# A cross-attention, convolution and expert kernel: splits of the expert weights moved in time, two shared experts summed in PSUM, a projection reordered by token block, one more expert turned round

**Profiler page.** One profiled execution on the slowest core, in us unless ns is written; L12 is line 12 of the kernel. 1 busy time (PEld: TensorE's weight loads), 2 busy tenths in 40 slices (PEclk: granted clock), 3 DMA queues, 4 the chain that ended last, 5 costly groups with the idle time before them and its releaser, 6 DMA issues.

```text
span 814.7 us, 14974 instructions
## 1 busy us (share of the span) xinstructions
PE 799.7 (98%) x5710; PEld 477.5 (59%) x5710; DVE 674.0 (83%) x1084; ACT 498.8 (61%) x748; POOL 104.7 (13%) x120
## 2 busy tenths in 40 slices
PE   8999999999999999999999999999999999999997
PEld 7544444444444444444444444457777776878976
DVE  5988888888888878887888787579898988978984
ACT  4856656665666566656655665251666765876863
POOL 0313343334323321100000000000000000000000
PEclk9999999999999999999999999999999999999999
DMA  9998989889998878988888785330839787885810
GB/s 373 263 317 267 288 271 260 263 237 280 272 303 277 268 259 263 248 266 272 272 251 257 225 238 148 88 164 2 316 122 388 271 322 289 312 310 186 334 54 27
DMA packets 124137, 200.01 MB, mean 245 GB/s; under 512 B 106802, under 2 KB 107314, under 8 KB 109108
## 3 DMA queue, kind: packets, MB, share of 16 engines
q1 hardware_dynamic: 123652, 198.54, 75.1%
q10 hardware_dynamic: 432, 0.79, 0.3%
HBM read 173.09 MB, written 0.52 MB: 213 GB/s over the span
## 4 chain that ended last, share of the span: by engine, by line
PE 91%; DVE 4%; ACT 2%; DMA 2%; issue 1%; SPq 0%; DVEq 0%; ACTq 0%
PE ps L1262 30%; PE ps L1234 29%; PE ps L1424 15%; PE ps L1468 5%; PE ps L1451 2%; DMA pTl<-pl 1%; PE ps L1191 1%; ACT wh L624 1%; PE ps L1551 1%; PE ps L1311 1%; PE ps L1459 1%; PE ps L1401 1%; PE ps L1519 1%; PE ps L1297 0%; PE ps L1299 0%
## 5 line engine op out<-in xcount | busy, mean ns | idle before, releaser
L1262 PE MATMUL ps<-cNh,pTh 128*128 128x512 f16 x392 | 148.6, 379 | 1.2 <-DMA pTl<-pl 1.2
L1262 PE MATMUL ps<-cNh,pTl 128*128 128x512 f16 x392 | 148.6, 379 | 0.0
L1262 PE MATMUL ps<-cNl,pTh 128*128 128x512 f16 x392 | 148.6, 379 | 0.0
L534 ACT ACTIVATE alpha<-dm 128x1 f32<-128x1 f32 x56 | 11.4, 203 | 186.3 <-DVE dm L805 186.3
L793 DVE TENSOR_TENSOR cNl<-rawN,cNh 128x1024 f16<-128x1024 f32 x112 | 123.2, 1102 | 0.0
L810 DVE TENSOR_TENSOR pl<-prob,ph 128x896 f16<-128x896 f32 x56 | 61.2, 1093 | 70.5 <-ACT prob L540 70.5
L912 DVE SCALAR_TENSOR_TENSOR wl<-wraw,wh 128x2048 f16<-128x2048 f32 (+1 forms) x53 | 118.6, 2243 | 0.3 <-DVE comb L1069 0.3
L788 DVE TENSOR_TENSOR cTl<-rawT,cTh 128x896 f16<-128x896 f32 x112 | 117.3, 1089 | 0.1
L624 ACT ACTIVATE wh<-wraw 128x2048 f16<-128x2048 f32 x52 | 98.8, 1904 | 11.4 <-PE ps L1262 9.9
L525 ACT ACTIVATE cNh<-rawN 128x1024 f16<-128x1024 f32 x112 | 99.7, 941 | 0.4 <-PE ps L1262 0.4
L521 ACT ACTIVATE cTh<-rawT 128x896 f16<-128x896 f32 x112 | 99.6, 944 | 0.0
(11 more groups left out here) (248 smaller groups left out, 1276.3 us busy)
## 6 DMA issues: line engine op xcount, KB each, us to landing
wraw<-wexp_dram SPq DMA_DIRECT2D x60, 1024.0 KB, 6.0
rawT<-ctx_t_dram SPq DMA_DIRECT2D x28, 1792.0 KB, 7.4
rawN<-ctx_nat_dram SPq DMA_DIRECT2D x28, 1792.0 KB, 11.8
land<-wmats_dram SPq DMA_DIRECT2D x8, 512.0 KB, 12.8
wts<-wmats_dram SPq DMA_DIRECT2D x1, 1024.0 KB, 8.1
pTh<-ph SPq DMA_TRANSPOSE x56, 3.7
pTl<-pl SPq DMA_TRANSPOSE x56, 3.1
wts<-wmats_dram ACTq DMA_DIRECT2D x1, 512.0 KB, 6.9
```

Of the source, the lines that this page charges most:

```text
L1262: last = mm(psO[:, b, :], p[:, t, b * P:(b + 1) * P], k[:, par, t], start=(t == 0 and p is pTh and k is cNh), stop=(t == KT - 1 and p is pTl))
```

**Starting point.**

| what | value |
|---|---|
| time, median of 3 runs | 815.19 us (814.94 to 816.96) |
| the profiled execution, its own time | 816.47 us |
| its span | 814.7 us |
| TensorE busy | 799.7 us (98%) |
| VectorE, ScalarE busy | 674.0 us (83%), 498.8 us (61%) |
| granted TensorE clock, mean of the span | 0.998 |
| 500 to 580 us (end of attention, projections, norms): TensorE busy | 20.00, 19.42, 18.96 and 18.87 of 20 us each |
| 580 to 815 us (experts): TensorE idle | 2.64 us in 620 to 660, 0.84 in 700 to 740, 0.57 in 740 to 780, 4.94 in 780 to 815, none elsewhere |
| chain of waits, second projection of one hidden block | 102 rows, not turned: 0.65 us; 86 rows, turned: 0.46 us |
| chain of waits, one group of three matmuls of the W2 projection | 0.65 us |
| chain of waits, rows turned back by transposes | 86 rows: 8 in 0.45 us |

**Computes.**

```python
x = x + attn(q=ln(x) @ Wq.T + bq, k=ctx @ Wk.T, v=ctx @ Wv.T + bv) @ Wo.T + bo       # softmax over 25,088 keys
z = ln(x);  x = x + z @ W1 + causal_depthwise_conv(z, table, 21 taps) @ W2 + bias
z = ln(x);  x = x + sum(ffn(z, shared_i) for i in range(2)) \
              + sum(combine[:, e] * ffn(z, e) for e in range(8))                        # top 2 of 8 experts
ffn(z, e) = (silu(z @ w1[e].T) * (z @ w3[e].T)) @ w2[e].T                               # hidden width 1024
```

**Change tried.**

- The first four pieces of expert 0 are loaded and split while the last attention windows still run (before: after the last one); pieces 0 and 1 of expert 1 are split on ScalarE ahead of the taps' end, and on VectorE the half splits around the last norm go; the landing buffers rotate with an offset of four, and expert 0's slab pairs lie in the tile wh, expert 1's in wl.
- SPLITS is a new table: 5, 10, 2, 10, 2, 10, 2 splits in experts 0 to 6 (before 7, 9, 5, 8, 6, 8, 3), with two each behind blocks 6 and 7 of experts 1, 3 and 5.
- Expert 1 accumulates on expert 0's sum in PSUM, and one combine serves both.
- The projection with W2 closes token block 0 one group of three matmuls earlier: its last group comes ahead of the last two of block 1.
- The 102-row expert is turned round too. Two routing steps come one block earlier, and the squares of the projection weights come one window later.

```diff
...
 PAIRS = 4
-FIRST = 17
+FIRST = 19
 TAPS = 21
...
 WIDE_AT = SEQ.index(ND)
-SPLITS = {0: {1: [(0, 5), (1, 0)], 3: [(1, 1)], 4: [(1, 2)], 5: [(1, 3)], 7: [(1, 4)]},
-          1: {1: [(1, 5)], 2: [(2, 0)], 3: [(2, 1)], 4: [(2, 2)], 5: [(2, 3)], 6: [(2, 4), (2, 5)], 7: [(3, 0)]},
-          2: {2: [(3, 1)], 3: [(3, 2)], 4: [(3, 3)], 5: [(3, 4)], 7: [(3, 5)]},
-          3: {1: [(4, 0)], 2: [(4, 1)], 3: [(4, 2), (4, 3)], 4: [(4, 4), (4, 5)], 6: [(5, 0)]},
-          4: {0: [(5, 1)], 3: [(5, 2)], 4: [(5, 3)], 5: [(5, 4)], 6: [(5, 5)], 7: [(6, 0)]},
-          5: {0: [(6, 1)], 2: [(6, 2)], 3: [(6, 3)], 4: [(6, 4)], 5: [(6, 5), (7, 0)], 7: [(7, 1)]},
-          6: {0: [(7, 2)], 2: [(7, 3)], 7: [(7, 4)]},
+SPLITS = {0: {1: [(1, 1)], 3: [(1, 2)], 4: [(1, 3)], 6: [(1, 4)], 7: [(1, 5)]},
+          1: {0: [(2, 0)], 1: [(2, 1)], 2: [(2, 2)], 3: [(2, 3)], 5: [(2, 4)], 6: [(2, 5), (3, 0)], 7: [(3, 1), (3, 2)]},
+          2: {4: [(3, 3)], 7: [(3, 4)]},
+          3: {0: [(3, 5)], 1: [(4, 0)], 2: [(4, 1)], 3: [(4, 2)], 4: [(4, 3)], 5: [(4, 4)], 6: [(4, 5), (5, 0)],
+              7: [(5, 1), (5, 2)]},
+          4: {4: [(5, 3)], 7: [(5, 4)]},
+          5: {0: [(5, 5)], 1: [(6, 0)], 2: [(6, 1)], 3: [(6, 2)], 4: [(6, 3)], 5: [(6, 4)], 6: [(6, 5), (7, 0)],
+              7: [(7, 1), (7, 2)]},
+          6: {4: [(7, 3)], 7: [(7, 4)]},
           7: {0: [(7, 5)], 2: [(8, 0)], 3: [(8, 1)], 4: [(8, 2)], 5: [(8, 3)], 6: [(8, 4)], 7: [(8, 5)]},
...
           9: {4: [(9, 5)]}}
+EARLY = 8
 SC = 1.0 / math.sqrt(D)
...
+        def lands(n):
+            return (n, 0) if n < 4 else ((n - 4) % PIECES, (n - 4) // PIECES + ((n - 4) % PIECES < 4))
...
             if n < 2 * PIECES:
-                return wh[:, n // PIECES, n % PIECES], wl[:, n // PIECES, n % PIECES]
+                pair = (wh, wl)[n // PIECES]
+                return pair[:, 0, n % PIECES], pair[:, 1, n % PIECES]
             if n == 2 * PIECES:
...
-        turned_out = [e for e in gathers if tokens[e] <= 3 * P // 4 or tokens[e] > P]
+        turned_out = [e for e in gathers if tokens[e] != P]
         out_of = {e: n for n, e in enumerate(turned_out)}
...
                     load_n(n + 1, 1 - par)
+                if n == NG - 1:
+                    split_t(NG)
+                    load_piece(0, 0)
+                    load_piece(0, 1)
+                turn(n, 0)
                 if square is not None:
                     load_square(square)
-                turn(n, 0)
+            def load_piece(expert, n):
+                at = lands(n)[0]
+                k = n % PIECES
+                sp.dma_start(landing[at], wexp[expert, :, k * PIECE:(k + 1) * PIECE]).then_inc(s_wraw[at], 16)
...
                     sp.dma_start(x1[:], tok_view(x)).then_inc(s_again, 16)
-                window(n, n % 2, more_t=(n < NG - 2), more_n=(n < NG - 1), square=n // 2 if n < FIRST and n % 2 == 1 else None)
+                window(n, n % 2, more_t=(n < NG - 2), more_n=(n < NG - 1), square=n // 2 if n < FIRST - 2 and n % 2 == 1 else None)
+            split_n(NG - 1)
+            load_piece(0, 2)
+            load_piece(0, 3)
             turn(NG - 1, 1)
-            def load_piece(expert, k):
-                sp.dma_start(landing[k], wexp[expert, :, k * PIECE:(k + 1) * PIECE]).then_inc(s_wraw[k], 16)
-            split_t(NG)
-            split_n(NG)
-            for k in range(4):
-                load_piece(0, k)
-            sp.wait_ge(s_xpl, 2)
-            sp.wait_ge(s_htl, DC)
-            load_piece(0, 4)
-            sp.wait_ge(s_norm, 3 * TB)
-            load_piece(0, 5)
-            for k in range(PIECES):
-                sp.wait_ge(s_wlo, k + 1)
-                load_piece(1, k)
+            for n in range(4, 2 * PIECES):
+                if n < 8:
+                    sp.wait_ge(s_wlo, n - 3)
+                elif n == 8:
+                    sp.wait_ge(s_xpl, 2)
+                    sp.wait_ge(s_htl, DC)
+                elif n == 9:
+                    sp.wait_ge(s_norm, 3 * TB)
+                else:
+                    sp.wait_ge(s_wlo, n - PIECES + 1)
+                load_piece(n // PIECES, n)
             sp.wait_ge(s_order, 1)
...
                 for k in range(PIECES):
-                    sp.wait_ge(s_wlo, PIECES * e - PIECES + k + 1)
-                    load_piece(routed + NS, k)
+                    sp.wait_ge(s_wlo, PIECES * e + k - PIECES + 1)
+                    load_piece(routed + NS, PIECES * e + k)
             for h in range(2):
...
             for n in range(1, FIRST):
-                window(n, n % 2, square=n - 1)
+                window(n, n % 2, square=n - 2 if 1 < n < FIRST - 1 else None)
             with act.Fori(FIRST // 2, (NG - 4) // 2) as i:
...
                     act.wait_ge(s_H if j < 4 else s_h2, HB * f + (4 if j == 4 else HB))
-                act.wait_ge(s_wraw[k], 16 * e + 16)
-                nc.scalar.activation(slab(n)[0], landing[k], ACT.Copy, scale=WSC).then_inc(s_whi, 1)
+                at, uses = lands(n)
+                act.wait_ge(s_wraw[at], 16 * uses + 16)
+                nc.scalar.activation(slab(n)[0], landing[at], ACT.Copy, scale=WSC).then_inc(s_whi, 1)
+            act.wait_ge(s_loN, 4 * NG)
+            for k in range(4):
+                split_hi(0, k)
             act.wait_ge(s_PV, 2 * NG)
-            split_hi(0, 0)
             for h in range(2):
...
                 nc.scalar.activation(t1h[:, 2 * h:2 * h + 2], cols(0)[:, 2 * h:2 * h + 2], ACT.Copy).then_inc(s_eva, 1)
-            split_hi(0, 1)
-            split_hi(0, 2)
+            split_hi(0, 4)
             for c in range(DC):
...
                                      scale=1.0 / WSC).then_inc(s_zh, 1)
-            split_hi(0, 3)
+            split_hi(0, 5)
             root(2)
...
             nc.scalar.activation(xph[:, 0:2, TAPS - 1:], xpad[:, 0:2, TAPS - 1:], ACT.Copy).then_inc(s_xph, 1)
+            split_hi(1, 0)
+            split_hi(1, 1)
             act.wait_ge(s_pe, 15)
...
                 nc.scalar.activation(xTh[:, 2 * h:2 * h + 2], cols(6)[:, 2 * h:2 * h + 2], ACT.Copy).then_inc(s_xh, 1)
-            split_hi(0, 4)
-            split_hi(0, 5)
...
                     for f, k in SPLITS.get(ahead, {}).get(at, []):
-                        if f > 0:
+                        if PIECES * f + k >= EARLY:
                             split_hi(f, k)
...
             for n in range(1, FIRST):
-                window(n, n % 2, square=n - 1, first=(n == 1))
+                window(n, n % 2, square=n - 2 if 1 < n < FIRST - 1 else None, first=(n == 1))
             with dve.Fori(FIRST // 2, (NG - 4) // 2) as i:
...
             accumulate(NG - 2, 0, 1)
-            for b in range(TB):
-                accumulate(NG - 1, 1, b, final=True)
...
                 hi, lo = slab(n)
-                last = V.scalar_tensor_tensor(lo[:, a:b], landing[k][:, a:b], WSC, hi[:, a:b], ALU.mult, ALU.subtract)
+                last = V.scalar_tensor_tensor(lo[:, a:b], landing[lands(n)[0]][:, a:b], WSC, hi[:, a:b], ALU.mult, ALU.subtract)
                 if b == PIECE:
...
+            for b in range(TB):
+                split_lo(0, b)
+                accumulate(NG - 1, 1, b, final=True)
             dve.wait_ge(s_PV, 2 * NG)
...
                                 ALU.subtract).then_inc(s_ev, 1)
-            for k in range(2):
+            for k in range(2, 4):
                 split_lo(0, k)
...
             summed_lo(1, 4)
-            split_lo(0, 2, 0, PIECE // 2)
...
             norm(2 * TB, macc, acc, mixed)
-            split_lo(0, 2, PIECE // 2)
             for h in range(2):
...
                                 ALU.subtract).then_inc(s_xl, 1)
-            split_lo(0, 3)
+            split_lo(0, 4)
             V.tensor_copy(t2[:], cols(6)).then_inc(s_ev, 1)
-            split_lo(0, 4)
+            split_lo(0, 5)
+            split_lo(1, 0)
...
-            routing = {(0, 1): route_top, (0, 2): route_weights, (0, 3): rows_lo, (0, 6): route_order,
-                       (0, 7): route_mine, (1, 4): route_places, (3, 0): route_places_t}
+            routing = {(0, 1): route_top, (0, 2): route_weights, (0, 3): rows_lo, (0, 5): route_order,
+                       (0, 6): route_mine, (1, 4): route_places, (3, 0): route_places_t}
...
                         bank = 5
-                    need(dve, s_macc, TB * e)
+                    need(dve, s_macc, TB * e if e >= NS else 0)
                     V.scalar_tensor_tensor(macc[:, b], ps[:, bank, :], comb[:, b, col:col + 1], macc[:, b],
-                                           ALU.mult, ALU.add).then_inc(s_macc, 1)
+                                           ALU.mult, ALU.add).then_inc(s_macc, NS if e == NS - 1 else 1)
...
                             rows_lo_out(e - 1)
-                        else:
+                        elif e >= NS:
                             combine(e - 1)
...
-            for n, c in enumerate((3, 0, 2, 1)):
-                pe.wait_ge(s_hth, n + 1)
-                for b in range(TB):
```

(26 more changed lines are left out.)

**After the run.** The edit cost 0.78% of the run time.

| | before | after |
|---|---|---|
| time, median | 815.48 us (814.94 to 816.96, 6 runs) | 821.93 us (819.68 to 825.49, 6 runs) |
| ratio, 95% interval | | 1.0078, 1.0058 to 1.0098 |
| profiled execution, its own time | 816.47 us | 821.14 us |
| its span | 814.7 us | 819.4 us |

The kernel is slower by 6.5 us. The two profiled executions differ by 4.7 us; the remaining 1.8 us is the place of each within its runs, and no trace shows it. The 4.7 us lie as follows. The milestones were read from TensorE's timelines of both kernels; each is the start of an expert's first projection, except where the row says otherwise.

What follows compares the result with a forecast made beforehand. The prediction took TensorE, busy 98% of the span, to bound the kernel. Its terms, -0.6 - 0.1 - 0.4 - 2.2 + 4.5 + 0.3, summed to +1.5 us: 816.5 us expected, range 811.0 to 820.0.

Steps and rivals of the forecast that it cites:

- the waits in the fourth and sixth experts: Before their last-block second projection: TensorE stalls about 2.9 us each, less 1.0 and 0.3 lost before; +4.5 us together.
- the 102-row expert: Turning this expert round saves 0.1 us in each of eight blocks and adds transposes of about 0.5: about -0.4 us.
- the strongest way to a slower end: Matmuls behind each 2.9 us stall run at half speed, adding some 1.5 us each, which gives 819.7 us.
- The 64-row expert: Two splits instead of five win 4 us; a ScalarE split ahead of its gathered rows takes back 1.9: net -2.2 us.
- The last norm: VectorE waits there for token block 0; closing that block one group of three matmuls earlier brings about 0.6 us.
- The early splits: Weight splits made early fill ScalarE time that cost nothing: a gain of about 0.1 us.
- the routing count one block earlier: A routing count moved one block earlier may wait, costing 0.3 us.

**Why the prediction was wrong.**

The forecast was 816.5 us, from a sum of +1.5 us, and within 811 to 820; measured were 821.93 us, 6.5 above before. **Main cause of the measured outcome:** the new table puts a second split behind block 7 of experts 1, 3 and 5, ahead of the last low part on ScalarE and VectorE. With only these three splits moved behind block 0 of the next expert the kernel took 815.70 us, a ratio to before of 1.0007 against 1.0078 with the change as it was. **The step that failed:** the term of +4.5 us for the waits in the fourth and sixth experts, which measured +7.1. A second one is the term of -0.4 us for the 102-row expert: from the eighth expert (170 rows) to the end of the span the kernel lost 1.5 us.

- **The waits in the fourth and sixth experts: the mechanism was right, the term was mis-sized.** The prediction gave each a wait of 2.9 us from a ScalarE split, silu, product, combine and two VectorE splits; the trace has 3.05 and 2.70 us, with these instructions in this order. That the sizes meet is in part luck: the parts named add up to 8.8 us and not to the 9.2 that the prediction wrote, so that 2.5 us would be left of each wait, and the trace has two parts that it did not name, the light expert's product and the low part itself, some 0.6 us together. It then took off 1.3 us that the light experts lost before and had +4.5 us. The two stretches, from the start of the fifth expert to that of the sixth and from there to the eighth, cost +2.71 and +4.36, 7.1 us in all. The missing 2.6 us are mostly the half clock: after the second wait TensorE's granted clock was 0.53 from 739.0 to 742.4 us, and a pair of 512-column matmuls took 1.01 us where 0.59 is usual. From the sixth expert's start to the eighth's TensorE was busy 47.35 us against 45.69 before, so the clock took about 1.7 us. The rest, 0.9 us, is mostly what the light experts (64, 74 and 86 rows) did not give back: before the change TensorE had waited 0.84 us in the 74-row expert and not at all in the stretch with the 86-row one, and 0.23 us of wait is still there. The prediction had named the half clock as the strongest way to a slower end, at 819.7 us, and left it out of the sum.
- **Both parts of the wait count.** The prediction added ScalarE's split and VectorE's two on one chain. With ScalarE's part of the three splits made behind the silu of block 7, and VectorE's left in place, the two waits were 1.83 and 1.91 us and the kernel took 819.24 us. So ScalarE's 1.9 us carried 1.2 and 0.8 of the waits: VectorE, which had idled 1.14 and 0.70 us for the late silu, was held by its two splits behind block 6 instead.
- **The half clock is not a fixed price.** Behind the 3.05 us wait the clock stayed at 1.00. Before the change a stretch at half rate (0.50 from 655.0 to 658.2 us) followed waits of at most 1.25 us each, in the 64-row expert, where TensorE ran 1.23 of the 3.0 us ahead of it. The Trainium skill, TensorE: Matmul & The Clock Gate, section "Part 1: The HAM clock gate (the "warmup" mystery)", holds that the array is throttled by default and that activity releases it. The trace agrees on the release: at the clock of 0.53 TensorE was busy 3.29 of 3.40 us, and behind that the clock was 1.00 again. Why only one of the two long waits was followed by the half clock stays open.
- **The 64-row expert: right.** Two splits in place of five were to win 4 us, and a ScalarE split ahead of the gathered rows was to take back 1.9: -2.2. The trace has the 1.9 us wait for the gathered rows, and -1.25 us up to the next expert and -1.37 in that one's first blocks, where the half clock of before is gone: -2.6.
- **The last norm: right.** Closing token block 0 one group of three matmuls earlier was to win 0.6 us, and the router logits start 0.57 us sooner relative to the attention's end; no run changed that order alone. The early splits brought nothing on this path (from the attention's last matmul to the next projection 2.67 us before, 2.73 after), where 0.1 was forecast, and the routing count one block earlier did not wait, where 0.3 was.
- **The 102-row expert: this step failed.** Its term for turning that expert round was -0.4 us, all from TensorE's matmuls. Turning saved 0.2 there. But a turned expert's combine comes one block later, and here that is the last block of the last expert: 1.41 us of VectorE ahead of the last low part, 0.5 us of wait, the last combine 0.7 us later. With this expert not turned (and the three splits moved) the kernel took 814.43 us against 815.70 (the intervals overlap slightly), and its last combine came 3.78 us after the last first projection, against 4.49. The prediction did not look behind that expert.
- **What stays open.** From the end of the last first projection to the end of the span the kernel lost 1.74 us; 0.7 are the combine. The other 1.0 lie in the last piece of the output, which landed 2.8 us after its issue and not 1.8; a transfer of instructions (0.01 MB on queue 14) lies among its packets, in the traces of all five kernels with the change or parts of it and not in that of the kernel before. That it is the cause was not tested, nor what calls for it. Nor was the further 1.8 us by which the medians differ more than the two traces.
- **The rest of the change by itself** (old table, everything else) took 816.81 us, ratio 1.0016 with an interval above 1. So the sum in PSUM, the early splits, the earlier norm and the turned expert together did not make the kernel faster; only the turned expert was taken out of them by a run.

**What to carry to other kernels.**

Where engines work in program order, a filler (here a weight split of 1.9 or 2.3 us) must be placed by what stands behind it, not by how early its data may be made: find the instruction that the bounding engine needs next and count what is queued ahead of it on each helper. A filler that needs the bounding engine's current block to end is the worst to queue there, because whatever waits for the same end comes later by nearly its length (here the silu, by 1.8 us). If a step moves one place later, look at the last round, where nothing behind it hides the shift.

**What the runs showed of the hardware.**

Two waits of TensorE of like length, 3.05 and 2.70 us, had different prices: the matmuls behind the first ran at the granted clock of 1.00, those behind the second at 0.53 for 3.4 us. So in this trace one wait cost its own length, and the other 1.7 us more, over half as much again.

At the end of the kernel the slowest piece of the output landed 1.8 us after its issue in the trace without a transfer of instructions in the last microseconds, and 2.5 to 3.1 us after it in the five traces with one; whether that transfer is the reason was not tested.
